# Contexts of two heads in one matmul, scores of round 0 between query and key products, and FFN rounding moved

**Trace summary.** How to read it: one execution, slowest core, us unless ns; L and a number is a source line. 1 busy time by engine, 2 the same in 40 slices (tenths; PEclk the granted TensorE clock), 3 DMA queues, 4 the chain that set the end, 5 groups by cost and what they waited for, 6 DMA issues and landing times.

```text
span 529.2 us, 10016 instructions
## 1 busy us (share of the span) xinstructions
PE 439.7 (83%) x3939; PEld 381.9 (72%) x3939; DVE 342.2 (65%) x773; ACT 210.5 (40%) x416; POOL 157.8 (30%) x128
## 2 busy tenths in 40 slices
PE   2999999999999898469797696784408959998996
PEld 2789999988979687159576584684307629996896
DVE  2464785794894676527697146677888487878434
ACT  1353545554646534221122223235850345752420
POOL 1362238229317800037322022000333000082630
PEclk9999999999999899859999599698658986997799
DMA  8934600000400500140000005900000000000000
GB/s 329 342 119 187 231 6 1 1 2 2 159 1 1 180 0 1 33 126 17 6 4 4 4 0 164 256 7 0 0 0 1 0 1 1 0 1 2 0 21 31
DMA packets 21965, 29.61 MB, mean 56 GB/s; under 512 B 9424, under 2 KB 17520, under 8 KB 21920
## 3 DMA queue, kind: packets, MB, share of 16 engines
q1 hardware_dynamic: 21920, 28.98, 17.0%
HBM read 28.32 MB, written 0.66 MB: 55 GB/s over the span
## 4 chain that ended last, share of the span: by engine, by line
PE 71%; DVE 18%; ACT 4%; issue 4%; DMA 2%; POOL 0%; SPq 0%; DVEq 0%; ACTq 0%
PE psum L364 41%; PE psum L1498 4%; PE psum L1353 3%; PE psum L1157 3%; PE psum L1412 3%; PE psum L1239 2%; PE psum L1325 2%; PE psum L756 2%; DMA at<-in_x_dram 2%; PE psum L1426 2%; PE psum L1173 1%; PE psum L1473 1%; PE psum L1248 1%; DVE at L1954 1%; DVE at L2033 1%
## 5 line engine op out<-in xcount | busy, mean ns | idle before, releaser
L364 PE MATMUL psum<-at,at 118*128 118x256 f32 (+7 forms) x1482 | 266.1, 336 | 5.5 <-DVE at L1760 1.6
L364 PEld LDWEIGHTS psum<-at,at 128*128 128x128 f32 (+1 forms) x1482 | 230.7, 201 | 21.1 <-DVE at L2165 2.7
L1030 POOL TENSOR_TENSOR at<-at,at 128x384 fp32r<-128x384 f32 (+6 forms) x46 | 65.8, 1452 | 178.9 <-ACT at L1693 50.1
L1760 DVE TENSOR_TENSOR at<-psum,at 118x512 fp32r<-118x512 f32 x45 | 31.0, 689 | 18.6 <-ACT at L1513 18.2
L1072 POOL TENSOR_TENSOR at<-at,at 128x256 f32<-128x256 f32 x28 | 21.1, 754 | 57.4 <-ACT at L1521 57.3
L1572 ACT COPY at<-psum 128x512 f32<-128x512 f32 x36 | 21.1, 586 | 33.3 <-PE psum L364 32.7
L1513 ACT CAST at<-psum 118x512 fp32r<-118x512 f32 x45 | 26.5, 592 | 16.9 <-PE psum L1157 16.2
L1157 PE MATMUL psum<-ident,at 128*118 128x128 f32 x180 | 28.1, 282 | 1.4 <-POOL at L1047 0.7
L1047 POOL COPY at<-at 128x1764 f32<-128x1764 f32 x12 | 19.9, 1661 | 27.3 <-PE psum L1157 14.6
L1521 ACT COPY at<-psum 128x256 f32<-128x256 f32 x36 | 13.4, 371 | 36.6 <-PE psum L364 36.5
L1157 PEld LDWEIGHTS psum<-ident,at 128*118 128x118 f32 x180 | 22.3, 141 | 6.7 <-issue 3.1
(11 more groups left out here) (248 smaller groups left out, 686.0 us busy)
## 6 DMA issues: line engine op xcount, KB each, us to landing
at<-in_x_dram SPq DMA_DIRECT2D x6, 2016.0 KB, 8.9
at<-in_L_attn_wq_dram SPq DMA_DIRECT2D x1, 1024.0 KB, 5.1
at<-in_L_attn_wk_dram SPq DMA_DIRECT2D x1, 1024.0 KB, 7.2
at<-in_L_attn_wv_dram SPq DMA_DIRECT2D x1, 1024.0 KB, 5.1
at<-in_L_attn_wo_dram SPq DMA_DIRECT2D x1, 1024.0 KB, 6.9
at<-in_L_ffn_gate_w_dram SPq DMA_DIRECT2D x2, 512.0 KB, 8.0
at<-in_L_ffn_up_w_dram SPq DMA_DIRECT2D x2, 512.0 KB, 8.9
at<-in_L_ffn_down_w_dram SPq DMA_DIRECT2D x1, 1024.0 KB, 7.7
```

Source lines behind the costliest of these rows:

```text
L364: m = pe.matmul(out, rounded(l), rounded(r), start=(n == 0), stop=(n == len(terms) - 1))
L1030: return nc.gpsimd.tensor_tensor(rounded(w), w, rounded(hi), ALU.subtract)
L1760: nc.vector.tensor_tensor(rounded(xT_lo[i % XT][0:CK, :]), bank(i % 2)[0:CK], rounded(xT[i % XT][0:CK, :]), ALU.subtract).then_inc(turned_ ...
```

**Starting point.**

| | us |
|---|---|
| median of 3 runs (531.31 to 535.37) | 534.97 |
| the profiled execution | 531.03 |
| its span in the profile | 529.2 |
| PE busy, share of the span | 439.7, 83% |
| DVE busy | 342.2, 65% |
| ACT busy | 210.5, 40% |
| POOL busy | 157.8, 30% |
| mean granted TensorE clock | 0.899 of full speed |

**Computes.**

```python
def _L0_attn_ref(x, wq, wk, wv, wo, rel_emb):
    q = (x @ wq).reshape(B, S, N_HEADS, D_KV)
    k = (x @ wk).reshape(B, S, N_HEADS, D_KV)
    v = (x @ wv).reshape(B, S, N_HEADS, D_KV)
    scores = jnp.einsum('bqhd,bkhd->bhqk', q, k)
...
    scores = scores + bias
    weights = jax.nn.softmax(scores.astype(jnp.float32), axis=-1).astype(scores.dtype)
    context = jnp.einsum('bhqk,bkhd->bqhd', weights, v).reshape(B, S, N_HEADS * D_KV)
    return context @ wo

def _L0_ffn_ref(x, w_gate, w_up, w_down):
...
    def lpbq_dequant(w):
        O, I = w.shape
        qmax = 2.0 ** (W_BITS - 1) - 1.0
        wb = w.reshape(O, I // BLOCK, BLOCK)
        s = jnp.maximum(jnp.max(jnp.abs(wb), axis=-1, keepdims=True) / qmax, 1e-12)
        wq = jnp.clip(jnp.round(wb / s), -qmax - 1.0, qmax) * s
        return wq.reshape(O, I)
    x = act_qdq(x)
    up = act_qdq(x @ lpbq_dequant(w_up).T)
    gate = act_qdq(x @ lpbq_dequant(w_gate).T)
...
h = _layernorm(h + _L0_attn_ref(h, L0_attn_wq, L0_attn_wk, L0_attn_wv, L0_attn_wo, L0_attn_rel_emb), axis=-1)
h = _layernorm(h + _L0_ffn_ref(h, L0_ffn_w_gate, L0_ffn_w_up, L0_ffn_w_down), axis=-1)
```

**Change tried.**

- A context matmul takes both heads of a pair: 128 columns of V as weights and the 64 probability columns of the two heads. Of its 128 by 64 result the two diagonal halves are wanted. Contexts go tile by tile (t) and no longer by rounds, each in two pieces.
- ScalarE copies the upper row half (head 0 of each pair) and VectorE the lower one, each from 64 partitions, for all groups.
- The scores of round 0 stand between the query and key products, those of rounds 1 and 2 behind value products 0 to 7, two head pairs' worth a product.
- The FFN's three matrices: the scales of two are taken after query/key copies 1 and 3, the first is rounded after copy 7, and the rest goes between the context copies. GpSimd does scaling and rescaling in turn, and its split of the gate matrix waits until the FFN's input tokens are quantised.

```diff
@@ -231,27 +231,35 @@
 
 FFN_BATCHES = 3 * NB * QB // (4 * P)
 KV_LAG = 3
-QUANT = {3: 0, 7: 1, 11: 2}
+QUANT, ROUND = {1: 0, 3: 1}, {7: 0}
 PV_POOL = 0
 LAST, EARLY = 35.0, 3
 QK_BANKS = (2, 3, 5, 6)
 NQK, NV = 16, 2 * NT
-ROUNDS, PIECES = NT // 2, 4
+ROUNDS, CTX_PIECES = NT // 2, 2
 
 
 def attention_order():
 
 
-    order = [("scores", 0, x) for x in range(PIECES)]
-    behind = {0: [("scores", 1, 0), ("scores", 1, 1)], 1: [("scores", 1, 2), ("scores", 1, 3)],
-              3: [("scores", 2, 0), ("scores", 2, 1)], 4: [("scores", 2, 2), ("scores", 2, 3)],
-              8: [("contexts", 0, 0)], 9: [("contexts", 0, 1)], 10: [("contexts", 0, 2)], 11: [("contexts", 0, 3)]}
+    order = []
+    for n in range(NQK):
+        order.append(("QK", n, 0))
+        if n % 2 and n >= 3:
+            order.append(("scores", 0, n // 2 - 1))
+    order.append(("scores", 0, 7))
+    behind = {}
+    for x in range(8):
+        behind.setdefault(x // 2, []).append(("scores", 1, x))
+        behind.setdefault(4 + x // 2, []).append(("scores", 2, x))
+    for x in range(CTX_PIECES):
+        behind[9 + x] = [("contexts", 0, x)]
     for n in range(NV):
         order += [("V", n, 0)] + behind.get(n, [])
-    return order + [("contexts", u, x) for u in (1, 2) for x in range(PIECES)]
-
-
-EXP_BEHIND = {0: 0, 3: 1, 7: 2}
+    return order + [("contexts", t, x) for t in range(1, NT) for x in range(CTX_PIECES)]
+
+
+EXP_BEHIND = {0: 0, 5: 1, 9: 2}
 
 
 GROUPS = (range(0, 3), range(3, S))
@@ -564,7 +572,7 @@
         FREE_AT = at_now(take)
         w_v_hi = take(2048).rearrange("p (k n) -> p k n", k=KC)
         smask = place_at(ATTN, 2 * NH * 30)
-        pexp = place_at(0, 2 * NH * 32)
+        pexp = place_at(ATTN + 3584, 2 * NH * 32)
 
         pT = [place_at(1024 * (u + 1), 2 * NH * 32).rearrange("p (a t c x) -> p a t c x", a=2, t=2, c=8) for u in range(ROUNDS)]
         take = area(28704)
@@ -873,25 +881,23 @@
             t, hf = (n - NQK) // 2, n % 2
             return copy(V[:, t, hf * 512:(hf + 1) * 512], bank(6 + n % 2))
 
-        def ctx_bank(u, q):
-
-            return (0, 1, 6, 7)[q] if u == 1 else 2 + q
+        def ctx_bank(t, q):
+
+            return (6, 7, 0, 1)[q] if t % 2 else 2 + q
 
         def score_blocks(u):
 
             return psum[:, u % 2 * 1024:(u % 2 + 1) * 1024].rearrange("p (h x) -> p h x", x=32)
 
-        def ctx_copy(copy, eng, done, u, quads):
-
-            eng.wait_ge(ctx_mm, u + 1)
-            for t in (2 * u, 2 * u + 1):
-                for q in quads:
-                    g = 4 * t + q
-                    n = GI if g < FULLG else RESTI if g == FULLG else 0
-                    if n:
-                        src = bank(ctx_bank(u, q), 256, t % 2 * 256).rearrange("p (c x) -> p c x", x=32)[:, :, 0:GI * S]
-                        m = copy(ctxT[:, :, :, g * GI:g * GI + n],
-                                 src.rearrange("p c (s i) -> p c s i", i=GI)[:, :, :, 0:n])
+        def ctx_copy(copy, eng, done, t, heads):
+
+            eng.wait_ge(ctx_mm, t + 1)
+            for q, par in product(range(4), heads):
+                g, rows = 4 * t + q, slice(par * DK, (par + 1) * DK)
+                n = GI if g < FULLG else RESTI if g == FULLG else 0
+                if n:
+                    src = bank(ctx_bank(t, q))[rows].rearrange("p (c a x) -> p c a x", a=2, x=32)[:, :, par, 0:GI * S]
+                    m = copy(ctxT[rows, :, :, g * GI:g * GI + n], src.rearrange("p c (s i) -> p c s i", i=GI)[:, :, :, 0:n])
             m.then_inc(done, 1)
 
         sb_ = tiny(S * NE)
@@ -997,7 +1003,7 @@
             sp.dma_start(ties[:, :], a["c_ties"].rearrange("a n -> (a n)").partition_broadcast(P)).then_inc(ld_small, 16)
             sp.dma_start(w_o, a["L0_attn_wo"].rearrange("(k p) n -> p k n", p=P)).then_inc(ld_attnw, 16)
 
-            sp.wait_ge(ctx_mm, NT // 2)
+            sp.wait_ge(ctx_mm, NT)
             sp.wait_ge(wo_mm, S)
             for i, n in enumerate(("WQ", "WK", "WV")):
                 sp.dma_start(l1nat[:, i * 512:(i + 1) * 512].rearrange("p (k n) -> p k n", n=C),
@@ -1093,21 +1099,29 @@
             for k in range(KC):
                 pool.wait_ge(v_hi, k + 1)
                 split(w_v[:, k], w_v_hi[:, k]).then_inc(v_lo, 1)
-            for i in range(3):
+            nc.gpsimd.memset(pexp, 0.0).then_inc(pexp_zero, 1)
+
+            def over(i):
                 w, scales = ffn_matrix(i)
                 pool.wait_ge(ffn_scale, i + 1)
                 nc.gpsimd.tensor_tensor(w, w, ffn_inv[:, scales].unsqueeze(2).to_broadcast([P, NB, QB]),
                                         ALU.mult).then_inc(ffn_over, 1)
-            pool.wait_ge(qkv_mm, NQK)
-            nc.gpsimd.memset(pexp, 0.0).then_inc(pexp_zero, 1)
-            for i in range(3):
+
+            def back(i):
                 w, scales = ffn_matrix(i)
                 pool.wait_ge(ffn_rounded, i + 1)
                 nc.gpsimd.tensor_tensor(w, w, ffn_abs[:, scales].unsqueeze(2).to_broadcast([P, NB, QB]),
                                         ALU.mult).then_inc(ffn_quant, 1)
 
+            for i in range(3):
+                over(i)
+                back(i)
+
             for i, (w, hi) in enumerate(((upT, upT_hi), (gateT, gateT_hi))):
                 pool.wait_ge(ug_hi_set, i + 1)
+                if i == 1:
+
+                    pool.wait_ge(hq_ready, S)
                 split(w, hi).then_inc(ug_lo_set, 1)
 
             for i, (w, hi) in enumerate(((e_gate, e_gate_hi), (e_up, e_up_hi))):
@@ -1262,7 +1276,7 @@
             pe.wait_ge(tok_end_dve, 1)
             pe.wait_ge(tok_end_act, 1)
             pe.wait_ge(qke_kept, 16)
-            for n in range(16):
+            def queries_keys(n):
                 if n >= 4:
                     pe.wait_ge(qkv_kept_dve if n % 2 else qkv_kept_act, (n - 4) // 2 + 1)
                 qk_product(pe, n, bank(2 + n % 4), EARLY, S).then_inc(qkv_mm, 1)
@@ -1271,13 +1285,6 @@
                     for j in range(S):
                         m = pe.matmul(bank(6, NH, j * NH), onehot[0:32, j * P:(j + 1) * P], relb[0:32, :], start=True, stop=True)
                     m.then_inc(bias_mm, 1)
-            pe.wait_ge(qkv_kept_act, NQK // 2)
-            pe.wait_ge(qkv_kept_dve, NQK // 2)
-            pe.wait_ge(qk_pads, 4)
-
-            def piece(u, x):
-
-                return list(product((2 * u, 2 * u + 1), range(8)))[x * 16 // PIECES:(x + 1) * 16 // PIECES]
 
             def values(n):
                 if n == 0:
@@ -1290,58 +1297,63 @@
                 product3(pe, rounded, bank(6 + n % 2), [(hT[:, k, slots], hT_lo[:, k, slots]) for k in range(KC)],
                          [(w_v_hi[:, k, cols], w_v[:, k, cols]) for k in range(KC)]).then_inc(qkv_mm, 1)
 
-            def scores(u, x):
-                if u >= 2:
-
+            def scores(u, c):
+                pe.wait_ge(qkv_kept_act, c + 1)
+                pe.wait_ge(qkv_kept_dve, c + 1)
+                pe.wait_ge(qk_pads, 4)
+                if u == 1:
+
+                    pe.wait_ge(qkv_kept_act, NQK // 2)
+                    pe.wait_ge(qkv_kept_dve, NQK // 2)
+                elif u >= 2:
                     pe.wait_ge(score_read, u - 1)
-                for t, c in piece(u, x):
+                for t in (2 * u, 2 * u + 1):
                     for q in range(4):
                         sl = slice(t * P + q * 32, t * P + (q + 1) * 32)
                         for par in range(2):
                             r = par * DK
                             m = pe.matmul(score_blocks(u)[q * 32:(q + 1) * 32, par * 16 + t % 2 * 8 + c, :],
                                           qT[r:r + DK, c, sl], kT[r:r + DK, c, sl], start=True, stop=True)
-                if x == PIECES - 1:
+                if c == 7:
                     m.then_inc(score_mm, 1)
 
-            def contexts(u, x):
-                pe.wait_ge(pT_ready, u + 1)
-
-                pe.wait_ge(qkv_kept_act, NQK // 2 + min(4 * (u + 1), NV))
-                if u == 0:
+            def contexts(t, x):
+                pe.wait_ge(pT_ready, t // 2 + 1)
+
+                pe.wait_ge(qkv_kept_act, NQK // 2 + 2 * (t + 1))
+                if t == 0:
 
                     pe.wait_ge(score_read, 2)
-                elif u == 1:
+                elif t == 1:
                     pe.wait_ge(score_read, 3)
                     pe.wait_ge(qkv_kept_act, NQK // 2 + NV)
                 else:
-                    pe.wait_ge(ctx_kept_act, u - 1)
-                    pe.wait_ge(ctx_kept_dve, u - 1)
-                for t, c in piece(u, x):
+                    pe.wait_ge(ctx_kept_act, t - 1)
+                    pe.wait_ge(ctx_kept_dve, t - 1)
+                for c in range(x * 8 // CTX_PIECES, (x + 1) * 8 // CTX_PIECES):
                     for q in range(4):
                         rows = slice(q * 32, (q + 1) * 32)
-                        for par in range(2):
-                            r, h = par * DK, 2 * c + par
```

(64 more changed lines are left out.)

**Forecast.** TensorE and VectorE were taken to set the end in turns between the first query/key product and the up product. Output product 6 us earlier plus split 3 us, less a little contention, together 8.5 us: 526.5 us, range 521 to 532.

**Effect.** The edit saved 2.8% of the run time.

The changed kernel takes 518.91 us (median of 4 runs, 516.9 to 520.26) against 534.09 us for the kernel before: ratio 0.972, 95% interval 0.9667 to 0.9772, 15.2 us less. In the two profiled executions the spans are 529.2 and 516.6 us, 12.6 us apart. The profiled execution of before took 531.03 us, less than any of the four behind its median, so the medians lie further apart than the spans.

A forecast was written before the change was run, and what follows sets the result against it.

The forecast's parts named there:

- Contexts to output product: From the end of the value products to the output product: five context tiles, then three weight transposes (2.9 us).
- The sum: Value products end near 279 us; output product starts near 297 us instead of 303.4, 6 us earlier, first microseconds at half clock.
- The size of a wide record: Context matmuls of 128 weight and 64 moving columns: estimated 30 ns each at full clock, 60 at half.
- The wrong term: Context matmuls on TensorE: 2 to 4 us for a tile of 128 slots, from records at full or half clock.
- The shorter softmax chain: VectorE's softmax chain: three roundings of 0.95 us leave, a 2.39 us product gets shorter; probabilities some 7 us earlier.
- Scores between the query and key products: Round 0's scores, about 5 us with a 1.9 us gap before the first value product, expected to cost 2.5 us.
- The split: GpSimd's split moves behind VectorE's products, one of which takes 3.39 us beside it, others 0.35: 3 us, a little given back.

**Why the prediction was wrong in size.**

The forecast was 526.5 us (521 to 532), from a gain of 8.5 us. The direction was right and the parts were named, but the kernel took 518.91 us against 534.09, 15.2 us less, outside the range.

**Main cause of the gain.** TensorE stood idle for 6.8 of 16.2 us among the context matmuls of one head each, and one matmul for two heads takes these gaps away. Before, 126 records and then a gap of 1.7 us came every 3.9 us. The first gap, of 1.6 us, stood at full clock; behind it the clock fell to 0.50 (1.2 GHz), and the gaps stayed as long. The wide matmul halves the records. The wide ones take 29 ns each, 126 of them 3.7 us, and TensorE is busy for 9.39 of 9.80 us. With the wide contexts alone in the kernel before, the stretch from the query/key products to the up product fell by 7.8 of 13.3 us and the kernel took 0.9879 of the time of before, 6.5 us less; with the narrow ones put back into the changed kernel it took 526.35 us for 518.91.

What the gap is: 126 records have 126 weight loads beside them, 252 instructions, and between 270 and 300 us the instruction queue moved 7 packets of 0.11 MB in all before, 16 KB each, and 4 after. The Trainium skill, page "Advanced Engine Details and Errata", section "ISA Cache", says that a cache line is 16 KB and holds 256 instructions; an estimate from that figure is a new line about every 126 matmuls with their weight loads, and the trace agrees, with 126 records to a gap and 16 KB to a packet. In the kernel before, the packets of the contexts start at 285.7, 289.6, 293.5 and 297.5 us, 3.9 us apart like the bursts, the first interval mostly at full clock and the others at half. That the engine waits for this refill is read from the traces; no run changed the supply itself, so it is argued and not shown.

**Contexts to output product: the step that failed.** The sum put the start of the output product 6 us earlier, near 297 us, and had it begin at half clock. Between the end of the value products (near 279 us) and the weight transposes this leaves some 15 us for five tiles of contexts; they took 10.6 us. The output product started at 294.15 us, 9.4 us earlier, and ran at full clock, which gave 1.0 us more in the product itself. The size of a wide record was right: 30 ns was estimated at full clock and 29 measured; 60 at half, and 51 was measured where the clock was low. The wrong term was the clock. I allowed 2 to 4 us for a tile, as if it would fall again, although the change takes away the gaps behind which it had fallen. It stayed at 1.00, a tile took 1.9 us, and the three weight transposes 1.9 instead of the 2.9 us I had added. VectorE's row-half copies are no faster than the full-height ones (mean 411 for 402 ns), but copies in a row overlap, four of them in 1.39 us: the 22 took 7.3 us and not the 8.8 us of the forecast.

**The shorter softmax chain.** The prediction had the last probabilities some 7 us earlier, from three roundings and a product that took 2.39 us beside GpSimd's rescaling. The product does take 0.33 us now, and the probabilities come 5.1 us earlier (286.07 to 281.0 us) and not 7, since VectorE now waits for scores and for ScalarE's exponential in between. The step counted this as part of a gain in its own right, and alone it is worth nothing: with the roundings moved alone, the kernel before went from 533.19 to 532.94 us (ratio 0.9999), and VectorE waited 4.95 us for TensorE's narrow contexts before its first copy. In the changed kernel it is protection. With the roundings put back, TensorE comes to its contexts early, is idle for 1.9 us just before 287.27 us, and runs the next 256 records at 51 ns each with the clock at 0.50; the kernel takes 529.11 us. With that wait filled by 64 further context records the clock stays at 1.00 and the kernel takes 520.65 us. So 8.5 of the 10.2 us that the roundings cost were the clock; on the stretch from the query/key products to the up product it was 7.6 of 8.3 us. The remainder, 1.7 us by the medians and 0.7 on the stretch, is for the late chain itself, and with four executions of each of two kernels it is not clear of noise.

The Trainium skill, page "TensorE: Matmul & The Clock Gate", section "HAM oscillation — how this bites in real kernels", describes something close with waits for DMA: such waits between short groups of matmuls let the engine fall back to the low clock, and the next group starts cold. The two runs agree in kind, with a wait for VectorE in place of the DMA: the window from 291 to 294 us holds 64 records at clock 0.50 without filling and 115 at 1.00 with it. The fall came behind the wait of 1.9 us, at about 288.4 us, and not at its start.

**Scores between the query and key products.** I expected the scores of round 0 to cost 2.5 us less there, of some 5. The chain of waits shows 1.1 us (23.8 to 22.7 us before the first value product): each piece costs 0.28 us and the order brings no wait, but a last piece and its wait stay in front of the value products. No run measured this part by itself. The value products ended at 281.66 us, not near 279: the same 512 score records stand between them before and after, and their stretch fell by 1.7 us only. The step was too early by 2.7 us, and the faster contexts hid it. The traces show one more thing that the new place of these scores may be worth. In two kernels that still made them in one burst, that with the wide contexts alone and that with the roundings moved alone, "issue" gaps of 2.29 and 1.97 us in the burst brought a clock of 0.50 for 3.4 us, from 258.9 and 253.5 us on, and the first value product took 2.93 and 2.55 us for 1.66 us. The profiled execution of the kernel before had the gap (1.90 us) and not the fall.

**The split.** The forecast was 3 us from a VectorE product that would no longer stand beside GpSimd's split of the gate matrix. This term was right: 3.0 us on the stretch (15.0 to 12.0 us). With the wait that holds the split back taken out, VectorE's product took 3.39 us again beside GpSimd's 3.54 us split, and the kernel 522.0 us. The Trainium skill, page "SBUF — State Buffer", section "Who interferes with whom", says that VectorE and GpSimd share one pair of ports under an exclusive lock. The rows agree: the product ends 0.16 us after the split, and away from it takes 0.35 us.

**What is left.** The parts measured on the stretch, 7.8 (wide contexts alone) and 2.8 (split), and the 1.1 us of the scores leave 1.6 of the 13.3 us to the rest together with what the parts do for each other. The stretches after the up product differ by 0.8 us and the medians by 2.6 us more than the spans; neither is explained by a run. By the spans alone, 12.6 us less, the time would have been about 521.5 us, just inside the range: the contexts' clock is the larger part of the miss, and these 2.6 us the rest.

**What to carry to other kernels.**

Where small matmuls come in bursts with "issue" gaps at equal distances, count the instructions between the gaps: if the count is always the same and the gaps are as long at full clock as at half, fewer and wider matmuls can be worth more than the columns that they waste. When a change removes idle time of TensorE, count two gains, the idle time and the low clock that followed it, and look for the next wait that could bring the clock down again. A shorter chain on another engine may be worth nothing alone and much in company, so price it against the order of work that the rest of the change leaves.

**What the runs showed of the hardware.**

- A long burst of narrow float32 records (32 rows, 64 weight columns, 32 moving columns) goes on at 126 records every 3.9 us, 31 ns each, although short bursts at full clock run at 13 ns (64 in 0.86 us). In the kernel before, the gap was 1.6 us at full clock and 1.7 to 1.8 us at half.
- A record of four times the product of columns, 128 by 64 for 64 by 32, costs 29 ns at full clock, so a wide one is no dearer than a starved narrow one. At half clock it takes 51 ns.
- An idle time of 1.9 us, with one of 0.77 us two microseconds before it, was followed by a clock of 0.57 in the window from 288 to 291 us and 0.50 from there to the end of the next 256 records, though TensorE was busy throughout them. The clock returned only at about 305.5 us, in the output product; what brought it back was not tested.
- Making part of the contexts over again, 64 records of 2 us in all, made a kernel 8.5 us faster, since it kept the clock.
